# Expert stage of a four-layer transformer: top-256 lists by a bit search and one-hot matmuls instead of full rank counts

## The diff under test

Ranks are no longer counted among all 2048 gates. Fifteen rounds, each of three trial thresholds (two bits) for all experts at once, find the exact 256th value: three compare-and-count operations on the transposed gates, one small matmul that sums the counts of an expert, and three small operations that keep the best trial. Marks above and equal to that value are turned back and summed by matmuls into places 1 to 256. For each expert and tile a one-hot matrix of 128 x 256 places is built on VectorE and multiplied on TensorE with five columns (the gate in three bf16 parts, tile and partition number), which lists values and row numbers of the 256 chosen rows. The rows are gathered by indirect DMA from normalised rows that the attention stage now stores in HBM; ranks for the codes are counted among the 256 only; codes are scattered to HBM, loaded once and reduced per row. Sinkhorn rounds now have the remaining layer-1 keys between them, the fifteen search rounds have layer 3's value projections, and layer 3's keys and layer 1's values stand after the last expert. An expert's steps follow its list by two to three experts. The core of the diff:

```diff
+            if (layer, g) in self.stored:
+                at.wait_ge(*self.stored[layer, g])
...
+        for g in range(3):
+            norms.stored[1, g + 1] = (self.st_xn, g)
+        norms.stored[2, 0] = (self.st_xn, 3)
...
-            out += self.norms.steps(1, u % 4) + [(self, "gate", (u % 4,))]
+            out += self.norms.steps(1, u % 4) + [(self, "store rows", (u % 4,)), (self, "gate", (u % 4,))]
...
+        elif step == "store rows":
+            g, = key
+            at.wait_ge(k.dv_xg, (1, g, 3))
+            e.dma_start(self.xn[512 * g:512 * g + 512, :].rearrange("(i p) n -> p i n", p=128), k.xg[:]).then_inc(
+                *self.st_xn.up(g, 16))
...
+    def order(self, mask, other):
+
+        divide, project, keys = self.att.divide_steps(15), self.att.project_steps(15), self.keys.key_steps()
+        out = [(self, "clear", ())] + other.load_steps()
+        out += divide[:-1] + keys[0:6] + divide[-1:] + project[0:4] + keys[6:8] + project[4:]
+        later = keys[8:]
+        for i in range(8):
+            out += [(self, "sum", (i,)), later[i], (self, "sink", (i,))]
+        out.append((self, "spread", ()))
+        values, splits = other.value_steps(), [(self, "split", (i,)) for i in range(4)]
+        for i in range(15):
+            out.append((self, "probe", (i,)))
+            out += splits[i - 1:i] if i else []
+            out += values[i:i + 1] + [(self, "settle", (i,))]
+        out += [(self, "mark", ()), (self, "place", ())] + mask.load_steps(0, 2) + [(self.keys, "ones", ())]
+        for x in range(11):
+            slots = {}
+            put = lambda t, *steps: slots.setdefault(t, []).extend(steps)
+            if 1 <= x < 9:
+                put(3, (self, "list", (x - 1,)))
+                put(5, (self, "cast", (x - 1,)))
+                put(9, (self, "pick", (x - 1,)))
+                put(15, (self, "order", (x - 1,)))
+            if 0 <= x - 2 < 8:
+                put(13, (self, "flip", (x - 2,)))
+            if 0 <= x - 3 < 8:
+                put(2, (self, "expert", (x - 3,)), (self, "put", (x - 3,)))
+            for t in range(NT):
+                if x < 8:
+                    out.append((self, "hot", (x, t)))
+                out += slots.get(t, [])
+        parts = other.part_steps()
+        out += mask.turn_steps(0, 2) + mask.load_steps(2, 4) + [(self, "codes", ())] + parts[0:4]
+        dense = weave((parts[4:], 0.0, 1.0), (self.keys.value_steps(), 0.05, 1.0))
+        out += [(self, "choose", ())] + [(self, "get", (t,)) for t in range(NT)] + dense[:13] + mask.turn_steps(2, 4)
+        adds = []
         for g in range(4):
-            out += [(self, "add", (t,)) for t in range(4 * g, 4 * g + 4)]
+            adds += [(self, "add", (t,)) for t in range(4 * g, 4 * g + 4)]
             if g < 3:
...
-        if step == "spread":
-            at.wait_ge(k.ac_misc, "gates")
-            e.dma_start(self.gates.rearrange("e (t n) -> (e t) n", n=128), self.GT[:]).then_inc(
-                *self.ld_g.up("gates", 16))
-            at.wait_ge(self.ld_g, "gates")
-            for x in range(8):
-                e.dma_start(self.W[:, x, :], self.gates[x:x + 1, :].to_broadcast([128, N])).then_inc(
-                    *self.ld_b[x].up("gates", 16))
...
+        elif step == "pick":
+            x, = key
+            if x == 0:
+                for g in range(4):
+                    at.wait_ge(self.att.st_xn, g)
+            at.wait_ge(k.dv_misc, ("who", x))
+            for h in range(2):
+                at.wait_own(k.pl_done)
...
+        elif step == "order":
+            x, = key
...
-            at.wait_ge(k.ac_misc, ("xs", t))
...
+            at.wait_ge(k.dv_misc, ("code", x))
+            for h in range(2):
+                e.indirect_dma_start(self.cd[:, :], bass.IndirectOffsetOnAxis(self.cell[:, x, h:h + 1], 0),
+                                     self.code[:, x, h:h + 1], None).then_inc(*self.st_code.up(x, 16))
...
-        elif step == "count":
-            t, x = key
...
 
...
-        elif step == "count":
-            t, x = key
-            at.wait_ge(k.dv_misc, ("count", *key))
...
-                             self.ind[:, (8 * t + x) % 4, lo - 128 * t:hi - 128 * t], start=t == 0 and x == 0,
-                             stop=hi // 128 - 2 == t and x == 7, skip_group_check=True)
-            if m:
-                m.then_inc(*k.pe_up.up(("E", *key)))
...
+        elif step == "probe":
+            i, = key
+            at.wait_ge(k.ld_e0, "all")
+            at.wait_ge(k.dv_misc, ("probe", i))
+            e.matmul(PS[:, 2, 0:3], self.same_expert, self.cnt[:], start=True, stop=True).then_inc(
+                *k.pe_misc.up(("probe", i)))
...
+        elif step == "place":
+            above, equal = (self.rowcnt[:, i:i + 1].to_broadcast([128, 128]) for i in range(2))
+            at.wait_ge(k.ac_misc, "marks")
+            ps = PS[:, 4, 0:128]
+            e.matmul(ps, self.before_row, self.mark[:, 0, :], start=True, stop=False)
+            e.matmul(ps, above, self.tiles_before, start=False, stop=True)
+            ps = PS[:, 4, 128:256]
+            e.matmul(ps, self.before_row, self.mark[:, 1, :], start=True, stop=False)
+            e.matmul(ps, equal, self.tiles_before, start=False, stop=False)
+            e.matmul(ps, above, self.same_expert, start=False, stop=True).then_inc(*k.pe_misc.up("places"))
+        elif step == "hot":
+            x, t = key
+            if key == (0, 0):
+                at.wait_ge(k.ac_misc, ("split", 1))
+                at.wait_ge(k.dv_misc, ("split", 3))
+            at.wait_ge(k.dv_misc, ("hot", *key))
+            e.matmul(PS[0:5, x % 2, 0:256], self.part[:, x, t, :], self.oh[:, (16 * x + t) % 24, :],
+                     start=t == 0, stop=t == NT - 1).then_inc(*k.pe_up.up(("E", *key)))
...
+            at.wait_ge(k.ac_misc, ("list", x))
+            if x > 1:
+                at.wait_ge(k.dv_misc, ("tally", x - 2))
+            e.matmul(PS[:, b, 0:256], self.pick_value, self.rows[:, x % 2, :], start=True, stop=True)
+            for h in range(2):
+                m = e.matmul(PS[:, b, 256 + 3 * h:259 + 3 * h], self.rows[:, x % 2, 128 * h:128 * h + 128],
+                             self.pick_all, start=True, stop=True)
+            m.then_inc(*k.pe_misc.up(("cast", x)))
...
+        elif step == "expert":
+            x, = key
+            b = self.dense.of(("expert", x))
+            at.wait_ge(k.pe_misc, ("expert", x))
+            e.activation(self.ye[:, x, :, :].rearrange("p h n -> p (h n)"), PS[:, b, :], ACT.Copy).then_inc(
...
-        elif step == "count":
-            t, x = key
-            n, i = N - 128 * t, 8 * t + x
-            ind, row = self.ind[:, i % 4, 0:n], self.W[:, x, t * 128:N]
-            at.wait_ge(k.pl_done, ("E", *key))
...
+        elif step == "probe":
+            i, = key
...
+                trial = self.bits[:, 0:3].bitcast(F32)
             else:
-                e.tensor_scalar(ind, row, G[:, t, x:x + 1], 0.0, ALU.is_gt, ALU.add,
-                                accum_out=self.cnt[:, t, x:x + 1]).then_inc(*k.dv_misc.up(("count", *key)))
...
+        elif step == "settle":
+            i, = key
...
+            at.wait_ge(k.pe_misc, ("probe", i))
+            e.scalar_tensor_tensor(out=held[:, 0:3], in0=PS[:, 2, 0:3], scalar=255.5, in1=trial, op0=ALU.is_ge,
+                                   op1=ALU.mult).then_inc(*k.dv_misc.up(("held", i)))
+            at.wait_ge(k.dv_misc, ("held", i))
+            e.tensor_reduce(best, held, AX.X, ALU.max).then_inc(*k.dv_misc.up(("settled", i)))
+            at.wait_ge(k.dv_misc, ("settled", i))
+            if i < 14:
+                e.tensor_tensor(self.trial[:, (i + 1) % 2, :], best.bitcast(I32).to_broadcast([128, 3]),
+                                self.bits[:, 3 * i + 3:3 * i + 6], ALU.bitwise_or).then_inc(
...
+        elif step == "hot":
+            x, t = key
+            n = 16 * x + t
+            at.wait_ge(k.dv_misc, "pos")
+            if n >= 24:
+                at.wait_ge(k.pe_up, ("E", (n - 24) // 16, (n - 24) % 16))
+            e.tensor_scalar(self.oh[:, n % 24, :], self.places, self.pos[:, x, t:t + 1], None, ALU.is_equal).then_inc(
+                *k.dv_misc.up(("hot", *key)))
...
-            e.scalar_tensor_tensor(out=w, in0=rk, scalar=self.best[:, t:t + 1], in1=sl, op0=ALU.is_equal,
-                                   op1=ALU.mult).then_inc(*k.dv_misc.up(("is", t)))
-            at.wait_ge(k.dv_misc, ("is", t))
-            e.tensor_tensor(w, w, G[:, t, :], ALU.mult).then_inc(*k.dv_misc.up(("w", t)))
...
+        elif step == "order":
...
+                at.wait_ge(k.dv_misc, ("code", x - 1))
+            e.tensor_scalar(seen[:, 0, :], row, val[:, 0:1], 0.0, ALU.is_gt, ALU.add,
...
+            e.tensor_scalar(seen[:, 3, 0:128], row[:, 128:256], val[:, 1:2], 0.0, ALU.is_gt, ALU.add,
+                            accum_out=tally[:, 1, 1:2]).then_inc(*k.dv_misc.up(("tally", x, 3)))
```

(173 more changed lines are left out.)

298 lines of the change are left out of this document (155 added, 143 removed).

## The program it belongs to

```python
gate_logits = jnp.einsum('bnd,de->bne', x, gate_w)           # 2048 rows, 8 experts
competitive_gates = sinkhorn(gate_logits)                    # 8 iterations, then exp
vals, idx = jax.lax.top_k(jnp.swapaxes(competitive_gates, -1, -2), M)   # M = 2048 // 8 = 256
gate_values = jnp.swapaxes(vals, -1, -2)
routed_indices = jnp.swapaxes(idx, -1, -2)
routed = x[b_idx, routed_indices]
outputs = jnp.einsum('ebmd,edf->ebmf', routed, experts)
outputs = outputs * jnp.transpose(gate_values, (2, 0, 1))[..., None]
routed_back = jnp.zeros_like(x).at[b_idx, routed_indices].set(vals_bmed)
```

## The kernel as it stood

| | |
|---|---|
| time, median of 3 runs | 2463.33 us (2458.9 to 2464.45) |
| the profiled execution's own time | 2469.11 us |
| span of its profile | 2467.3 us |
| busy share of the span | TensorE 91%, VectorE 71%, ScalarE 50%, GpSimd 8% |
| granted TensorE clock, mean | 0.924 of full speed |
| the counts (697 to 872 us), busy of 175 us | VectorE 150.81, ScalarE 133.44, TensorE 127.52, GpSimd 93.09 us |

### Profiler output for the unedited kernel

One profiled execution on the slowest core, in us unless ns is written; L12 is line 12 of the kernel. 1 busy time (PEld: TensorE's weight loads), 2 busy tenths in 40 slices (PEclk: granted clock), 3 DMA queues, 4 the chain that ended last, 5 costly groups with the idle time before them and its releaser, 6 DMA issues. The chain is left out here.

```text
span 2467.3 us, 36156 instructions
## 1 busy us (share of the span) xinstructions
PE 2243.6 (91%) x13842; PEld 1186.3 (48%) x13842; DVE 1746.3 (71%) x3634; ACT 1244.0 (50%) x1702; POOL 194.1 (8%) x233
## 2 busy tenths in 40 slices
PE   8999999999657868999988999878999999999888
PEld 3232323223322355778666877654344444443487
DVE  4787878885579844342654666868799999997385
ACT  3555555554258721112533333421688777876753
POOL 1000000000035520000000000001000000000011
PEclk9899999998778878999988999885899999998889
DMA  4000000000131142210001111022301111010232
GB/s 136 1 10 9 10 8 8 10 10 5 52 140 42 70 158 78 94 36 1 13 6 58 67 68 56 5 45 72 73 9 21 28 18 31 2 36 2 73 132 71
DMA packets 63557, 108.65 MB, mean 44 GB/s; under 512 B 13417, under 2 KB 45173, under 8 KB 62357
## 3 DMA queue, kind: packets, MB, share of 16 engines
q1 hardware_dynamic: 61428, 101.61, 13.2%
q0 software_dynamic: 1536, 4.20, 0.5%
q10 hardware_dynamic: 418, 0.50, 0.1%
HBM read 88.01 MB, written 17.73 MB: 43 GB/s over the span
## 5 line engine op out<-in xcount | busy, mean ns | idle before, releaser
L2909 DVE TENSOR_REDUCE pm<-PS 128x1 f32<-128x512 f32 x768 | 473.7, 684 | 45.4 <-PE PS L2748 44.2
L2870 ACT ACTIVATE P<-PS 128x1024 f32<-128x1024 f32 (+1 forms) x416 | 422.5, 1024 | 125.6 <-PE PS L2786 123.1
L2748 PE MATMUL PS<-Ks,Qs 49*128 49x512 f32 x768 | 304.6, 484 | 18.7 <-DMA Qs<-q_parts 12.5
L2786 PE MATMUL PS<-Qs,Ks 51*128 51x512 f32 (+1 forms) x832 | 311.5, 460 | 0.4 <-ACT P L2870 0.4
L745 ACT ACTIVATE P<-PS 128x1024 f32<-128x1024 f32 (+1 forms) x208 | 213.5, 1026 | 172.0 <-PE PS L655 120.8
L2806 PE MATMUL PS<-P,V 128*17 128x256 f32 (+2 forms) x3072 | 262.5, 415 | 1.4
L669 PE MATMUL PS<-P,V 128*64 128x512 f32 (+1 forms) x832 | 227.6, 626 | 0.0
L834 DVE TENSOR_TENSOR acc<-acc,P 128x1024 f32<-128x1024 f32 (+1 forms) x176 | 214.5, 1219 | 2.8 <-DVE acc L834 0.5
L2786 PEld LDWEIGHTS PS<-Qs,Ks 51*128 51x128 f32 (+1 forms) x832 | 128.2, 186 | 172.7 <-issue 141.3
L393 POOL TENSOR_TENSOR rstd<-rstd,half 128x4 f32<-128x4 f32 x25 | 28.5, 1141 | 1857.6 <-DVE rstd L325 1857.6
L2748 PEld LDWEIGHTS PS<-Ks,Qs 49*128 49x128 f32 x768 | 128.2, 196 | 52.7 <-DVE pm L2909 29.0
(11 more groups left out here) (374 smaller groups left out, 4687.7 us busy)
## 6 DMA issues: line engine op xcount, KB each, us to landing
mi<-in_mask SPq DMA_DIRECT2D x32, 800.5 KB, 4.3
We<-in_L_ffn_w SPq DMA_DIRECT2D x16, 1024.0 KB, 6.7
Wg<-gate_rows SPq DMA_DIRECT2D x8, 1024.0 KB, 13.0
Qs<-q_parts SPq DMA_DIRECT2D x90, 64.0 KB, 2.8
R<-denominators SPq DMA_DIRECT2D x30, 128.0 KB, 2.9
Ks<-k_parts SPq DMA_DIRECT2D x18, 200.1 KB, 5.9
q_parts<-T SPq DMA_DIRECT2D x6, 512.0 KB, 2.8
k_parts<-Tk SPq DMA_DIRECT2D x6, 400.0 KB, 2.7
```

The source lines that it names most:

```text
L2748: m = e.matmul(PS[:, b, :], self.Qs[rows, s, pr, q0:q0 + 128], self.Ks[rows, s, pr, cs], start=True, stop=not masked)
L2786: m = e.matmul(ps, self.Ks[rows, s, pr, ks], self.Qs[rows, s, pr, q], start=True, stop=not masked)
L2870: e.activation(self.P[0:r, n % 4, :, :], PS[0:r, b:b + 2, :], ACT.Exp, scale=0.25).then_inc(*k.ac_exp.up((3, n)))
L2909: e.tensor_reduce(self.pm[:, u % 2, i, c:c + 1], PS[:, ring.of(("max", key)), :], AX.X, ALU.max).then_inc(*k.dv_max.up((3, *key)))
```

## Timing with the edit

Faster: a run takes 3.3% less time than it did.

The changed kernel takes 2378.49 us (median of 4 runs, 2375.25 to 2385.41) against 2461.11 us before (4 runs); the ratio is 0.9672, interval 0.964 to 0.9705. That is 82.6 us faster.

A forecast was written before the change was run, and what follows sets the result against it. The expert stage's chain to the first gather of results was taken as the bound: 689 + 53 + 8 + 68 + 16 = 834 us instead of 909, 75 us earlier; hence 2390 us, 2362 to 2422 eight times in ten.

The forecast's parts named there:

- the strongest rival: Search-twice run: TensorE, busy 92% of the span, sets the time; its removed counts' matmuls (83 us) won; no chance given.
- five terms: Last gates to first gather: Sinkhorn rounds with keys 21 us, search 53, transposes/marks/places 8, lists 68, last expert 16.
- The forecast's way to a slower kernel: Expert stage: hand-offs set the pace, 7 us a search round, 16 an expert; gather at 946, kernel 2500 us; slower 0.04.
- The keys of layer 1 fit into the Sinkhorn rounds for nothing: Before the search: the keys' 8 us move into the Sinkhorn rounds, which keep their 21 us.
- Search, 3.6 us a round, 53 us: Threshold search from 689 us: own chain 2.9 us a round, projections 3.0 us or more; estimated 3.6, in all 53 us.
- Transposes, marks and places, 8 us: Between search and lists: transposes, marks and places together take 8 us.
- Lists, 8.5 us an expert, as VectorE's work: Lists: sixteen one-hot operations of 0.28 us plus about 4 us for ranks and codes; 68 us for eight experts.
- The last expert's tail, 16 us: After the lists: the last expert's gather, matmul and store take 16 us until the first gather of results.
- Projections moved behind the gather "may cost a few us": Behind the first gather of results: moved projections fill waits there and may cost a few us.

## Looking back

### Why the forecast of a faster kernel was right, and which of its steps missed

**Main cause.** The kernel became 82.6 us faster because ranking each gate against all later ones, 174.8 us with VectorE busy for 150.6 of them, was replaced by a bit search of 46.5 us, marks and places of 3.5 us and one-hot lists of 61.2 us, which need 65.7 us of VectorE. The way from the end of the ranking to the first gather of results also shrank, from 37.1 to 19.6 us, because all but the last experts had been done by then; but the lists are longer for having the experts in between. With all experts put back behind the lists, search, marks and lists took 93.4 us, the way to the first gather 29.3 us and the kernel 2369.1 us: the cheaper ranking carries the gain without that overlap. Against the gain, the stretch from the gather to layer 1's first projection grew from 24.9 to 31.4 us. All this lies on one chain, and the chain counts: with the search run a second time (26.4 us more of hand-offs, 2.8 us more of TensorE work) the first layer-1 projection came 23 us later and the kernel took 2400.6 instead of 2378.5 us. Had TensorE's removed work been the cause, the strongest rival, that run would have taken 2379 to 2384 us.

**The whole.** The forecast was 2390 us, 73 us less than the 2463.33 us known then, with 2362 to 2422 us as range; 2378.5 us came. It had put the first gather at 834 us, and it was issued at 822.8, 86 us earlier than before instead of 75. That it came so close is partly luck. From the last gates to the first gather its five terms missed by +5.7 us (Sinkhorn rounds with the keys), -6.5 (search), -4.5 (marks and places), -6.8 (lists) and +3.6 (the last expert's tail), which leaves 8.5 us too much; 2.8 us more were gained ahead of them. The forecast's way to a slower kernel, 7 us a search round and 16 us an expert if hand-offs set the pace, did not come about: rounds took 3.34 us, and lists 5.2 to 9.5 us each.

**The keys of layer 1 fit into the Sinkhorn rounds for nothing: missed.** The forecast kept 21 us; the stretch took 27, of which 1.0 us is the gates' transpose that the forecast had counted with the marks. A key projection of 3.01 us stands in TensorE's queue ahead of every second round's small matmul, and VectorE subtracts the key's low part (0.58 us) between two rounds; two rounds take 6.45 us where they took 5.14. What the move saved is 29.5 less 27.0 us, not 8.

**Search, 3.6 us a round, 53 us: right cause, too long.** TensorE's value projections set the pace, 3.34 us a round at half clock, 46.5 us. That the round came out near is luck in part: the forecast added up the durations of a projection's six matmuls at a mean clock, 3.0 us. At half clock they last 0.69 and 0.73 us, 4.2 us added up, but they overlap. A round's own chain had been put at 2.9 us; it takes 1.76 us (three counts, each followed by the next after 0.27 us, a matmul, three small operations). With the projections moved behind the last expert the search took 26.3 us.

**Transposes, marks and places, 8 us: 3.5 us, and 1.0 us of transpose ahead of the search.** The small hand-offs were over-sized in the same way.

**Lists, 8.5 us an expert, as VectorE's work: a like size for another reason, so luck.** The first lists took about 5.2 us and those with an expert between 8.3 us on average, 61.2 us against 68. VectorE's one-hot operations last 0.28 us as forecast, but one starts every 0.20 us, and an expert needs about 5 us of VectorE. The forecast gave the bf16 output as the reason for 0.28 us; the operation of 0.35 us that it started from writes bf16 too, and what differs is the input, fp32 there and bf16 here. (The Trainium skill, "VectorE: DVE Perf Modes", section "The perf-mode tier table", puts an operation with one tensor source in a faster tier when all is bf16 in SBUF than when it is fp32; the trace agrees, 0.28 us against 0.35 us for 128 x 256 with an fp32 input.) The rest was waiting: the matmul that spreads a finished list stood behind an expert's matmuls of 2.0 to 3.7 us in TensorE's queue, and VectorE waited for it 18.0 us in all. With the expert's matmuls placed behind that spread the wait fell to 2.0 us, the lists to 45.4 us and the kernel to 2362.3 us. So the order in TensorE's queue, and not VectorE's work, made the 8.3 us. In that run the expert's matmuls also stopped alternating between the two clock levels; how much of the gain is due to that was not tried by itself.

**The last expert's tail, 16 us: 19.6 us, and another wait than the forecast's.** The forecast named the last expert's gather, matmul and store. That expert's result was ready 8.4 us after the last code. What the first gather waited for was the load of all codes, which the forecast left out: in the queue of SyncE, which issues these transfers, it stood behind the store of that result and two mask loads of 800 KB each; it was issued at 812.93 us and landed 7.3 us later (VectorE idle for the last 5.2 us), and seven small operations follow. No run moved this load, so what its place in the queue costs is not shown. Nor did the overlap as ordered help: with all experts behind the lists the first gather came 8 us sooner, not later.

**Projections moved behind the gather "may cost a few us": right, 6.5 us.** Moving more of them there gained nothing that can be told from noise: with layer 3's value projections and some steps of its keys there too, the first gather came 20.8 us sooner but the first layer-1 projection only 1.6 us, and the kernel took 2374.4 us against 2378.5.

### What to carry to other kernels

Price a replaced algorithm stage by stage along the chain of waits, and check a term's reason as well as its size: a pace that fits the busy time of one engine can be a wait for an in-order queue, and then moving one step in that queue can be worth as much as taking work away (here one changed number in the order of steps gave 16 us). Look at the DMA queue in the same way: a small load that the chain waits for can stand behind large ones that are used later. Independent work put into waits is free only as far as it is shorter than the wait; a projection of more than 3 us in a round of 1.76 us sets the round. When a step is moved in an experiment, look at what stands behind it in every engine's queue, or the run measures its own edit.

### What the runs showed of the hardware

- In the search TensorE was busy 43.59 of 46.5 us, and the granted clock was 0.50 (1.2 GHz) throughout. Its 2.9 us of idle time are two gaps, 1.3 us ahead of the first and 1.6 us ahead of the last round's matmul; for the 43.3 us between them the trace records no gap. Just before the search TensorE had been busy 15 of 27 us, at a mean clock of 0.56. The same projections behind the experts, at a mean clock of 0.99, took 1.77 us from one to the next; in the search a round of one projection and a matmul of 0.19 us took 3.34 us. (The Trainium skill, "TensorE: Matmul & The Clock Gate", section "What's actually happening", lets the clock follow how busy the engine has recently been; here an engine that the trace shows busy without a gap stayed at the lower level for 43.3 us, and the measurement decides.)
- In the lists the first six experts' eight matmuls took 3.3 to 3.7 and 2.0 us in turn, at a granted clock of 0.53 to 0.57 and of 1.00, with idle gaps of 0.5 and 1.3 us around them and a mean clock of 0.88. With the gaps closed by the other order they took 2.6 us once and 2.0 us from then on, mean 0.96.
- A counting operation of 128 x 128 on VectorE lasts 0.34 us but is followed by the next after 0.27 us, and from the end of a round's last count over a matmul on TensorE and three small operations to the next round's first count 0.9 us pass (1.76 less 0.27, 0.27 and 0.34). The forecast's 2.9 us a round, less three counts of 0.34 us, had left 1.9 us for that.
